# Attention scores of two heads at once on the two halves of TensorE's rows

**Trace summary.** The page is one execution under the profiler, slowest core; times in us unless marked ns, Lnnn a source line. Parts: engine busy times, 40 slices in busy tenths (PEclk is TensorE's granted clock), DMA queues, the critical chain, the costliest instruction groups (busy, mean ns, idle before and its releaser), DMA issues. The chain is left out here.

```text
span 1723.2 us, 35023 instructions
## 1 busy us (share of the span) xinstructions
PE 1572.0 (91%) x14122; PEld 1429.3 (83%) x14122; DVE 1300.9 (75%) x2269; ACT 1177.9 (68%) x2181; POOL 55.2 (3%) x67
## 2 busy tenths in 40 slices
PE   7899799999995888798989999998799999999982
PEld 3788799999975777787978888888798888888882
DVE  6996999989468999995357777766733777777577
ACT  3455788888656999896457788873434777887434
POOL 0000000000000100000001000001100000000030
PEclk9899899999997999899999999999899999999995
DMA  4113222300006321112955333004067333200501
GB/s 180 55 53 101 83 70 76 122 31 2 1 1 176 120 91 61 61 32 86 245 151 150 91 89 85 16 2 134 1 158 205 94 78 78 64 2 1 123 5 59
DMA packets 76435, 139.33 MB, mean 81 GB/s; under 512 B 16849, under 2 KB 50353, under 8 KB 74992
## 3 DMA queue, kind: packets, MB, share of 16 engines
q1 hardware_dynamic: 76272, 137.06, 28.2%
HBM read 96.22 MB, written 29.45 MB: 73 GB/s over the span
## 5 line engine op out<-in xcount | busy, mean ns | idle before, releaser
L2125 DVE CUSTOM_DVE_ANT_0 probs_att<-banks,logs_or_y 125x1250 f32<-125x1250 f32 x160 | 233.6, 1460 | 124.9 <-PE banks L2019 123.5
L1028 PE MATMUL banks<-ident,probs_gat 125*125 125x125 f32 x1600 | 214.1, 283 | 46.7 <-ACT probs_gat L1132 46.1
L2081 ACT COPY probs_t_att<-banks 125x375 f32<-125x375 f32 (+1 forms) x480 | 205.0, 532 | 72.1 <-PE banks L2029 72.1
L2073 ACT ACTIVATE probs_att<-probs_att,neg_max_att 125x1250 f32<-125x1250 f32 x160 | 218.4, 1365 | 48.5 <-DVE neg_max_att L2125 48.5
L1028 PEld LDWEIGHTS banks<-ident,probs_gat 125*125 125x125 f32 x1600 | 194.7, 195 | 57.3 <-ACT probs_gat L1132 57.1
L1132 ACT ACTIVATE probs_gat<-probs_gat,neg_max_gat 125x1250 f32<-125x1250 f32 x160 | 214.7, 1342 | 34.3 <-DVE neg_max_gat L1301 33.8
L1301 DVE CUSTOM_DVE_ANT_0 probs_gat<-probs_gat,log_counts 125x1250 f32<-125x1250 f32 x160 | 236.8, 1480 | 0.1
L2040 PE MATMUL banks<-probs_t_att,v_rows 125*64 125x125 f32 x3200 | 189.5, 272 | 0.9 <-ACT feature_cols L2088 0.9
L2029 PE MATMUL banks<-ident,probs_att 125*125 125x125 f32 x1600 | 189.3, 273 | 0.0
L1039 PE MATMUL banks<-h,probs_t_gat 125*125 125x128 f32 x1600 | 188.9, 274 | 0.0
L2040 PEld LDWEIGHTS banks<-probs_t_att,v_rows 125*64 125x64 f32 x3200 | 170.6, 136 | 19.5 <-ACT probs_t_att L2081 17.7
(11 more groups left out here) (258 smaller groups left out, 2892.9 us busy)
## 6 DMA issues: line engine op xcount, KB each, us to landing
a_pair<-a_src_rows SPq DMA_DIRECT2D x46, 625.0 KB, 4.8
q_first<-q_rows SPq DMA_DIRECT2D x12, 1000.0 KB, 11.2
logs_or_y<-log_rows SPq DMA_DIRECT2D x20, 546.9 KB
q_rows<-q_out_qkv SPq DMA_DIRECT2D x40, 250.0 KB, 4.6
q_att<-q_rows SPq DMA_DIRECT2D x8, 1000.0 KB, 10.8
w_rows<-in_L_gnn_W_dram SPq DMA_DIRECT2D x12, 512.0 KB, 13.7
log_counts<-counts_fr SPq DMA_DIRECT2D x50, 122.1 KB
k_halves<-k_low_qkv SPq DMA_DIRECT2D x20, 250.0 KB, 3.9
```

The source lines that it names most:

```text
L1028: block_t = pe.transpose(turned(u)[:, i // 2, (i % 2) * P:(i % 2 + 1) * P], probs[:, u % PROBS, i * P:(i + 1) * P], k.ident[0:P, 0:P])
L2073: act.activation(probs[:, u % SLOTS], probs[:, u % SLOTS], ACT.Exp, scale=-1.0, bias=neg_max[:, column(u)], accum_out=sums[:, column(u)]). ...
L2081: act.copy(probs_t[:, u % TURNED, lo:hi].rearrange("p c n -> p (c n)"), turned(u, j)).then_inc(piece_saved, 1)
L2125: dve.tensor_tensor_reduce(probs[:, u % SLOTS], scores, logs[:, t % KEPT], -1.0, -FLOOR, ALU.add, ALU.min, neg_max[:, column(u)]).then_inc ...
```

**Timings so far.**

| | us |
|---|---|
| time, median of 3 runs (1725.14 to 1726.7) | 1726.23 |
| the profiled execution, its span | 1723.2 |
| TensorE matmul busy | 1572.0 (91%) |
| TensorE weight load busy | 1429.3 (83%) |
| VectorE busy | 1300.9 (75%) |
| ScalarE busy | 1177.9 (68%) |
| GpSimd busy | 55.2 (3%) |

**Task.**

```python
for l in range(L):                                    # 2 layers
    q = ((x @ Wq[l].T + bq[l]) * scaling).reshape(n, H, DH)
    k = (x @ Wk[l].T).reshape(n, H, DH)
    v = (x @ Wv[l].T).reshape(n, H, DH)
    scores = jnp.einsum('ehd,ehd->eh', q[tgt], k[srcidx])
    m = jax.ops.segment_max(scores, tgt, num_segments=n)
    p = jnp.exp(scores - m[tgt])
    s = jax.ops.segment_sum(p, tgt, num_segments=n)
    w = p / (s[tgt] + 1e-16)
    agg = jax.ops.segment_sum(w[:, :, None] * v[srcidx], tgt, num_segments=n)
```

**Modification.** The projection leaves keys in two tiles `k_high` and `k_low` of [128, 4, 1250] and queries in five chunks of [128, 2, 4, 250], all in SBUF as they come out, two heads on the two halves of the partitions. A score is now that of a pair: three passes (high x high, high x low, low x high) over 64 rows for each of the two heads, the instructions of the two heads interleaved. In PSUM the scores of a pair take 2500 columns of five banks; turned pieces and the weighed result share the other three. The transfers of keys and queries are gone. The order of the units is changed to pairs, on all engines, and the weights of the next stage are loaded and split at other places.

```diff
-        def score(u):
-            t, h = tile_of(u), u % H
...
-            if u >= 1:
-                pe.wait_ge(masked, u)
-            for half in range(2):
-                for a, width in pieces(N):
-                    total = pe.matmul(scores[:, a:a + width], q[r % 2][:, h, half, t % 2 * P:(t % 2 + 1) * P],
-                                      k_halves[:, h, a:a + width], start=half == 0, stop=half == 1)
+        def score(p):
+            t, c = p // PER_TILE, p % PER_TILE
+            halves = q_chunks[t // 2][:, :, c, t % 2 * P:(t % 2 + 1) * P]
+            if p >= 1:
+                pe.wait_ge(masked, 2 * p)
+            even, odd = columns(0), columns(1)
+            streams = []
+            for o, found in ((0, even), (1, odd)):
+                begin = 0
+                for a, b in found:
+                    for i in range(3):
+                        streams.append((begin, o, a, b, i))
+                        begin += b - a
+            for _, o, a, b, i in sorted(streams):
+                half, keys = ((0, k_high), (0, k_low), (1, k_high))[i]
+                if o == 1 and i == 0 and (a, b) == odd[-1]:
+                    pe.wait_ge(shared_done, p + 1)
+                total = pe.matmul(k.psum[0:P, a:b], halves[own(o), half], keys[own(o), c, a - o * N:b - o * N],
+                                  start=i == 0, stop=i == 2)
+                if o == 0 and i == 2 and (a, b) == even[0]:
+                    total.then_inc(shared_done, 1)
             total.then_inc(scored, 1)
...
+        def columns(odd):
+
+            lo, hi = odd * N, (odd + 1) * N
+            edges = [lo] + [b for b in range(0, 8 * BANK, BANK) if lo < b < hi] + [hi]
+            found = list(zip(edges, edges[1:]))
+            return found[-1:] + found[:-1] if odd == 0 else found[1:] + found[:1]
+
+        def ring(pair, tenant):
+            return (5 + (pair * TENANTS + tenant) % 3) * BANK
...
-        for p in range(1, PAIRS):
-            turn(2 * p)
-            turn(2 * p + 1)
-            if 2 * p + 4 < UNITS:
-                score(2 * p + 4)
-            weigh(p - 1)
-            if 2 * p + 5 < UNITS:
-                score(2 * p + 5)
-        weigh(PAIRS - 1)
+        for p in range(PAIRS + 2):
+            if p < PAIRS:
+                score(p)
+            if p == 0:
+                by_rows(CHUNKS - 1, (1,))
+            if p == 1:
+                pe.wait_ge(k.v_saved, CHUNKS + 1)
+            if 1 <= p <= PAIRS:
+                turn(2 * p - 2)
+            if p >= 2:
+                weigh(p - 2)
+            if 1 <= p <= PAIRS:
+                turn(2 * p - 1)
...
-            for u in (2 * p, 2 * p + 1):
-                save_turned(u)
-            for u in (2 * p + 3, 2 * p + 4):
-                if u < UNITS:
-                    exponential(u)
-            save_att(p - 1)
...
+        for p in range(PAIRS + 2):
+            if 1 <= p <= PAIRS:
+                save_turned(2 * p - 2)
...
+            if p < PAIRS:
+                exponential(2 * p)
...
+            if p >= 2:
+                save_att(p - 2)
+            if p < PAIRS:
+                exponential(2 * p + 1)
+            if 1 <= p <= PAIRS:
+                save_turned(2 * p - 1)
...
         def save_k(s):
             act.wait_ge(k_summed, s + 1)
-            for odd in range(2):
-                saved = act.copy(like_banks(k_at(odd, odd, s)), by_feature(0)[own(odd)])
-            saved.then_inc(k_high_done, 1)
+            act.copy(like_banks(k_high[:, :, nodes(s)]), by_feature(0)).then_inc(k_high_done, 1)
...
-        def store_k(r):
-            sp.wait_ge(k_low_done, r + 1)
-            for odd in range(2):
-                sp.dma_start(k_at(1 - odd, odd, r).bitcast(F32), k_low[own(odd), r % 2].bitcast(F32)
-                             ).then_inc(k_stored[r % 2], 16)
-
-        def store_q(r):
-            sp.wait_ge(q_low_done, r + 1)
-            for odd in range(2):
-                for half in range(2):
-                    sp.dma_start(q_rows.rearrange("r c (pair odd) half n -> r odd half c pair n", odd=2)[r, odd, half],
-                                 q_out[own(odd), half].bitcast(F32)).then_inc(k.q_stored, 16)
```

More of the change, by code:

```diff
@@ L1431, in __init__ @@
         q_size, x_size = 4 * C * W, 8 * C * W
-        self.k_halves = base
-        self.q_out = base + 4 * H * N
+        self.k_high, self.k_low = base, base + 4 * C * N
+        self.w1 = base + 8 * C * N
         self.wk = gat.HIDDEN
         self.x_high = self.wk + 2 * weight
-        self.x_low, self.k_low = self.x_high + x_size, self.x_high + 2 * x_size
+        self.x_low = self.x_high + x_size
+        self.wo = self.x_high
+        self.w2 = self.wo + 2 * weight
         self.y, self.v_rows = gat.ROWS, gat.ROWS + gat.HALF
-        self.q_first = gat.ROWS + 2 * gat.HALF
-        self.wq = self.q_first + 8 * H * W
+        room = gat.ROWS + 2 * gat.HALF
+        self.q_chunks = (self.w1, room, room + 8 * C * W, self.w2, self.wk)
+        self.wq = room + 16 * C * W
         self.wv = self.wq + 2 * weight
@@ L1442, in __init__ @@
         self.e = self.q + q_size
-        self.w1, self.wo = self.q_out, self.x_high
-        self.w2 = self.wo + 2 * weight
         self.bias_rows = self.w1 + 8 * C * F * 128
-        self.q_second = self.wk
         self.probs = self.wq
@@ L1467, in three_passes, with project_parts @@
     return pe.matmul(out, w_low, x_high, start=False, stop=last)
-def project_parts(k, ctx, places, x, x_cols, sources, weights, ready, loaded, bq, q_rows, q_first, k_halves, v_rows, logs, log_rows,
+def project_parts(k, ctx, places, x, x_cols, sources, weights, ready, loaded, bq, q_chunks, k_high, k_low, v_rows, logs, log_rows,
               gat, x_rows):
@@ L1488, in project_parts @@
     q = at("q", [128, C, W], F32, places.q)
-    q_out = at("q_out", [128, 2, C, W], F32R, places.q_out)
-    k_low = at("k_low", [128, 2, C, W], F32R, places.k_low)
     bias, scaled_bias = sb("bias", [128, C]), sb("scaled_bias", [128, C])
@@ L1496, in project_parts @@
                                               "k_high_done", "k_low_done", "v_saved"))
-    k.q_stored = nc.alloc_semaphore(f"q_stored{k.layer}")
-    k_stored = [k.sem(f"k_stored{slot}_qkv{k.layer}") for slot in range(2)]
     x_stored, prefetched = k.sem(f"x_stored_qkv{k.layer}"), k.sem(f"prefetched_qkv{k.layer}")
-    q_first_loaded = k.sem(f"q_first_loaded_qkv{k.layer}")
     w_loaded = [[k.sem(f"w_loaded{j}_{c}_qkv{k.layer}") for c in range(C)] for j in range(3)]
@@ L1512, in project_parts @@
                     "deviation_done", "inverse_done", "normed", "turned", "cols_saved", "rows_stored"))
-    k.q_saved, k.k_summed, k.k_low_done, k.v_summed, k.v_saved, k.k_stored = q_saved, k_summed, k_low_done, v_summed, v_saved, k_stored
-    k.q_first_loaded, k.first_logs_loaded, k.cols_stored = q_first_loaded, prefetched, x_stored
+    k.q_saved, k.q_low_done, k.k_low_done, k.v_summed, k.v_saved = q_saved, q_low_done, k_low_done, v_summed, v_saved
+    k.first_logs_loaded, k.cols_stored = prefetched, x_stored
     def by_feature(i):
@@ L1522, in product, with v_bank @@
         return k.psum[:, at:at + W]
-    def v_bank(t):
-        return k.psum[0:P, (4 + t) * BANK:(5 + t) * BANK]
+    def v_bank(s, t):
+        at = (4 + t if s < CHUNKS - 1 else 6 + t) * BANK
+        return k.psum[0:P, at:at + BANK]
     def turn_bank(t):
@@ L1531, in like_banks @@
         return v.rearrange("p (b c) n -> p b c n", c=2)
-    def own(odd):
-        return slice(odd * CH, (odd + 1) * CH)
     def nodes(s):
         return slice(s * W, (s + 1) * W)
-    def k_at(rows, odd, s):
-        return k_halves[own(rows)].rearrange("p (c odd) n -> p odd c n", odd=2)[:, odd][:, :, nodes(s)]
     def project_sync(sp):
@@ L1575, in project_sync @@
         if closing:
-            for t in range(A):
+            for t in range(T):
                 store_rows(t)
[L1578 to L1593, removed]
             sp.wait_ge(cols_saved, T)
             sp.wait_ge(rows_stored, 32 * T)
-            load_logs(0)
-            load_logs(1)
+        for t in range(4):
+            load_logs(t)
         sp.dma_start(x_cols.rearrange("(c p) n -> p c n", p=128), x[:]).then_inc(x_stored, 16)
[L1599 to L1604, removed]
     def project_tensor(pe):
@@ L1643, in by_rows @@
                     for i, (v, w) in enumerate(((xh, high), (xh, low), (xl, high))):
-                        total = pe.matmul(v_bank(t), v, w[:, c, :], start=c == 0 and i == 0, stop=c == C - 1 and i == 2)
+                        total = pe.matmul(v_bank(s, t), v, w[:, c, :], start=c == 0 and i == 0, stop=c == C - 1 and i == 2)
             total.then_inc(v_summed, 1)
@@ L1702, in save_q @@
             act.wait_ge(q_saved, s + 1)
-            if s >= 1:
-                act.wait_ge(k.q_stored, s * 64)
-            act.copy(q_out[:, 0], q[:]).then_inc(q_high_done, 1)
+            act.copy(q_chunks[s][:, 0], q[:]).then_inc(q_high_done, 1)
         def save_last_v(t):
```

(177 more changed lines are left out.)

**Estimate beforehand.** The prediction took TensorE to bound the kernel where the change acts. From 1726 us it took 52 for shorter scores, added 8 for tighter slots and took 4 for the projection: 1678 us, range 1660 to 1712.

**Effect.** The edit saved 0.52% of the run time.

The changed kernel takes 1714.99 us (median of 9 runs, 1712.33 to 1718.14), the kernel before, run beside it, 1725.14 us (9 runs, 1720.28 to 1727.34). The ratio is 0.9948, 95% interval 0.9936 to 0.996: 10 us or 0.5% faster, where 48 us were forecast.

The account below looks back on a forecast made before the run.

Parts of the forecast that it names:

- TensorE sets the pace of the attention: Attention stretch: TensorE is the limit, busy 276.7 of 280 us, against ScalarE 221.2 and VectorE 208.5.
- the two row halves run side by side: Pair scores: both halves stream at once; otherwise 1.31 us more per pair, 1831 us in all (slower: chance 0.16).
- The gain in the stream: Scores of a pair: streaming 3750 columns with the halves side by side takes 0.65 us less per pair.
- The step of 0.52 ns a column: Scores before: 2 x 2500 columns stream in 2.59 us, 0.52 ns a column, the price then used for the new scores.
- a new score, forecast as 1.94 us: New score of a pair: 3750 columns at 0.52 ns, with both row halves side by side, take 1.94 us.
- the period of 6.35 us: One pair of heads in the attention: about 6.35 us after the change, where it took 6.99 us.
- The rows of matmuls, in which the prediction saw no idle time: TensorE timeline before, one pair of heads: score, two turns, score and weighing fill 6.99 us with no idle time between.
- The 8 us taken back for tighter slots: Attention PSUM: three banks for turned pieces and weighed result make turns wait for ScalarE's copies, some 0.1 us per pair.
- The 4 us for the projection: Projection: transfers of keys and queries and half-height copies vanish, but TensorE is busy there anyway; 4 us gained, both layers.
- -52 us: Attention scores: 0.65 us less per pair over 80 pairs in two layers, 52 us saved.

**Why the prediction was wrong.**

The main cause of the small gain: scores over 64 rows add two changes of the array's tile shape to each pair of heads, and each stops TensorE for nearly 0.2 us. The shape changed twice in a pair before, into the half-width weighing and out of it, and changes four times now. With the changed kernel's order, copies and waits between engines kept and the same 3750 columns streamed over all 128 rows, so that the two changes of shape go, the kernel took 1688.4 us: 26.6 us less than the changed kernel, 0.33 us per pair. (That run's sums are not the scores wanted; only its time counts.) The other way round, a small 128-row matmul put into the middle of each pair's score, for two more changes of shape, took 26.3 us more than the same small matmul over 64 rows. That comparison also makes the streams of both row halves end together, which no run took apart; but ahead of the score no two streams have to meet, and the change there costs 0.19 us by itself: from a turn of ten transposes to the score it took 1.28 us with 64-row scores and 1.09 with 128-row ones. The Trainium skill says on its page TensorEngine Tiling (Array Packing), section Tiling Modes, Key Properties, that changing the tiling mode, not just the tile, drains TensorE. The trace agrees, with pauses of 0.18 us behind the score and 0.19 us ahead of it.

Point by point:

- That TensorE sets the pace of the attention was right. It is busy 272.3 of 280 us there after the change, and the pace followed its stream in every run. ScalarE, at 222.7 us, has some room: with the changes of shape away the period fell to 6.53 us, and ScalarE kept up.
- That the two row halves run side by side was right, though no row of before showed it. 18 matmuls of 7500 columns take 1.74 us without the pause behind them; 5000 columns over all 128 rows, one after the other, took 2.19 us (median of the pairs). The same section of TensorEngine Tiling (Array Packing) in the Trainium skill says that tiles operate independently, loads and matmuls both. The trace agrees: besides the matmuls, two weight loads for the two halves take 0.18 us together, and one alone takes 0.18.
- The gain in the stream was forecast as 0.65 us per pair and is 0.56: over all 128 rows and in the new order, 5000 columns a pair instead of 3750 took 44.7 us more, and the halves take their 3750 columns in about the time of the full array (1.74 against 1.72 us). The step of 0.52 ns a column took the scores from start to start, and so counted in the pause ahead of the weighing (0.24 us of idle loads); that stays. At the 0.45 ns a column which that run gives it would have come out. This is 7 of the 38 us by which the gain was missed. That a new score, forecast as 1.94 us, took 1.93 from start to start is luck: a column was priced too high, and the pause behind the score made up for it.
- The step that failed is the period of 6.35 us: it put the new score time between turns and weighing that were thought to stay as long as before. Instead the two turns of a pair take 2.70 us from start to start where they took 2.10, and the period is 6.92 us. The changes of shape had no term in the sum, though the trace of the kernel before held their price. The rows of matmuls, in which the prediction saw no idle time, don't show it, as their durations overlap. The weight loads do: in each pair of before they stand idle for 0.24 us into the half-width weighing and 0.17 us out of it, and not between score and turn. The same price for two more changes would have been 0.34 to 0.41 us per pair, 27 to 33 us in all; 26.6 us were measured.
- The 8 us taken back for tighter slots were about right in size: with the columns of before streamed over 128 rows in the new order the kernel took 8 us more than the kernel before. The place was another. In the steady pairs no turn waits for ScalarE's copy; the weighing does, because its result goes into a PSUM bank that the first turned piece has to leave. From a turn of ten to the weighing it takes 1.42 us in the changed kernel. In the kernel before, a weighing also stands right behind a turn at the end of a layer, with all that it needs copied more than 2 us earlier; it comes after 1.28 us, 0.19 beyond the ten transposes, for the change of shape alone. The other 0.14 us, 11 us in 80 pairs, is the wait: the copy of the first piece ends at 1008.28 us (1007.70 + 0.58), and the weighing begins at 1008.33. No run took that wait away. The end of the attention before, then one pair of after:

```profile
1159.63 1.17 PEld L2029 LDWEIGHTS banks<-ident,probs_att 125*125 125x125 f32 x10 [0.17 <-DVE probs_att L2136]
1160.91 2.13 PEld L2040 LDWEIGHTS banks<-probs_t_att,v_rows 125*64 125x64 f32 x40
...
1006.91 1.17 PEld L2000 LDWEIGHTS banks<-ident,probs_att 125*125 125x125 f32 x10 [0.18 <-DVE probs_att L2098]
1007.70 0.58 ACT L2042 COPY probs_t_att<-banks 125x500 f32<-125x500 f32 x1 [0.55 <-PE banks L2000]
1008.33 2.13 PEld L2009 LDWEIGHTS banks<-probs_t_att,v_rows 125*64 125x64 f32 x40 [0.25 <-ACT probs_t_att L2042]
```

- The 4 us for the projection are not shown. The first score of the first layer starts at 876.3 us instead of 878.5, but in the four runs with the same projection and other scores it starts at 876.9 to 879.3. The 36 MB of transfers that went were off the path, as far as the times tell.

The gain adds up from whole times, each step the difference of two kernels: the new order, slots and projection, with the columns of before, +8.0 us; 1250 columns less for a pair, -44.7 us; the 64-row scores with their two changes of shape in place of full-height ones, +26.6 us; together -10.1 us. The prediction had +4 us (8 less 4), -52 us and nothing for the third. The median periods of the pairs in the traces go the same way: 6.97, 7.10, 6.53 and 6.92 us, so +0.13, -0.57 and +0.39. That makes 4 us in 80 pairs; the other 6 us of the gain lie outside these steady pairs, and no run took them apart.

**What to carry to other kernels.**

Count the changes of tile shape in a loop before splitting the array: a half-height or half-width group saves only what its stream is shorter by, less about 0.2 us for each change into it and out of it. Here 0.56 us saved for a pair had to pay for 0.33 us of changes, because a group held only one pair's scores; with PSUM filled by five banks of scores and three of turned pieces there was no room for a longer group. And take the cost of a group from its weight loads as well as from its matmuls: a pause that belongs to the step into the next group otherwise passes for time of its columns.

**What the runs showed of the hardware.**

- A change between full-height and 64-row matmuls costs 0.16 to 0.20 us in each direction, and one between full-width and half-width about as much (0.19 us in, 0.17 out). The profile may put the name of another engine behind that gap (0.18 us "DVE" behind the 64-row score); it went when the shape stayed, with the same divisions. A real wait can stand in the same gap: of the 0.33 us between turn and weighing in the changed kernel 0.14 us are one.
- Two row halves with streams of unlike lengths (226, 286, 452 and 512 columns) overlap well: 3750 columns on each half in 1.74 us, as against 1.72 us for 3750 columns over all rows.
- A matmul of 32 columns with its own weight load, put between others of its shape on one row half, cost 0.10 to 0.13 us per pair, far more than 32 columns at 0.45 ns.
